# One core, a small language-model layer: the v copy ahead of k's exponential on ScalarE, and k's subtraction ahead of statistics and logits on VectorE

## The diff under test

On ScalarE, the copy of v out of PSUM (scaled by the first norm's factor) is issued between q's and k's exponential, in place of behind the normalized rows. On VectorE, in odd steps, k's maximum is followed by a wait for it and by k's subtraction; the statistics and the logits come behind it. At the old place of the subtraction, behind the wait for statistics and logits, there is now a memset of a tile of 128x2, `last_denom`.

```diff
@@ scalar: sequence(p, a, half)
                     if live(t + 1, TILES):
                         q_exp(t + 1, np_, nb, 1 - j)
+                        v_copy(t + 1, nb, 1 - j)
                         k_exp(t + 1, nb, 1 - j)
                     if j == 0 and live(p - 2):
                         wait(act, s_slots[a], 16 * 2 * TOP * (half - 1))
                         normalize_second(p - 2, a)
-                    if live(t + 1, TILES):
-                        v_copy(t + 1, nb, 1 - j)
                     if live(t + 1, TILES):
                         qT_copy(t + 1, 1 - j)
@@ vector: odd(p, a)
                 if more:
                     subtract_max(t + 1, 0, ps_q, q_prime, 0, s_qT, s_qs)
                     head_max(t + 1, ps_k, 1, s_k)
+                    step.wait()
+                    subtract_max(t + 1, 0, ps_k, k_prime, 1, s_c, s_ks)
                 if live(p + 2):
                     stats_of(p + 2, stats)
                 if live(p - 1):
                     stats_of(p - 1, stats2)
                 if live(p - 2):
                     read_logits(p - 2)
                 step.wait()
                 if live(p - 2):
                     dve.wait_ge(s_lgr, p - 1)
-                if more:
-                    subtract_max(t + 1, 0, ps_k, k_prime, 1, s_c, s_ks)
+                nc.vector.memset(last_denom[:, :], 0.0)
                 if live(p + 2):
                     moments_of(a, stats, moments, s_mom)
```

## The program it belongs to

```python
x = layernorm(h)
q, k, v = split(x @ w_qkv.T)                  # per head; q is scaled by 64 ** -0.5
q_prime = exp(q @ proj.T - max_over_features) # the same for k_prime
context = einsum('sf,sd->fd', k_prime, v)     # per chunk of 128 tokens and head
D_inv   = 1 / (q_prime @ k_prime.sum(0) + 1e-4)
h = h + ((q_prime @ context) * D_inv) @ w_out.T + b_out
x = layernorm(h)
gates = softmax(x @ Wg + bg)                  # the two largest choose and weigh the experts
h = h + sum_of_two(w * (relu(x @ W1[e] + b1[e]) @ W2[e] + b2[e]))
```

## Baseline

| | before |
|---|---|
| median of 3 runs | 405.99 us (405.57 to 406.38) |
| profiled execution, its own time | 406.87 us |
| its span in the profile | 405.0 us |
| mean granted TensorE clock, share of full | 0.952 |
| busy: TensorE, VectorE | 335.8 us (83%), 316.5 us (78%) |
| busy: ScalarE, GpSimd | 248.9 us (61%), 252.3 us (62%) |
| VectorE busy from 140 to 180 us of the span | 34.35 of 40 us |
| TensorE busy from 140 to 180 us | 35.99 of 40 us |
| ScalarE busy from 140 to 180 us | 29.27 of 40 us |
| ScalarE idle ahead of k's exponential, for k's subtraction, 60 to 210 us | 27.0 us in 24 steps |
| VectorE idle ahead of q's maximum, for the q product, 60 to 210 us | 8.5 us in 12 steps |
| k's exponentials, first to last start | 32.6 to 218.2 us |

### One profiled run, no edit

One profiled execution on the slowest core, in us unless ns is written; L12 is line 12 of the kernel. 1 busy time (PEld: TensorE's weight loads), 2 busy tenths in 40 slices (PEclk: granted clock), 3 DMA queues, 4 the chain that ended last, 5 costly groups with the idle time before them and its releaser, 6 DMA issues. The chain is left out here.

```text
span 405.0 us, 11659 instructions
## 1 busy us (share of the span) xinstructions
PE 335.8 (83%) x2966; PEld 289.5 (71%) x2966; DVE 316.5 (78%) x1191; ACT 248.9 (61%) x664; POOL 252.3 (62%) x552
## 2 busy tenths in 40 slices
PE   1948999999889898898998885999999999999100
PEld 0725777777677676676676784999999999999000
DVE  7586888888898888988898798887877777777064
ACT  2325777777766677767777463567767767767100
POOL 5021144877888877888877878866766666667300
PEclk9995999999999999999999999899999999999755
DMA  5085510000000000000002123322222222221398
GB/s 146 31 228 142 148 42 21 32 29 16 20 28 31 32 30 15 15 29 29 29 25 59 39 74 100 108 77 72 79 74 71 76 75 69 76 75 42 97 316 236
DMA packets 39375, 29.69 MB, mean 73 GB/s; under 512 B 4749, under 2 KB 35816, under 8 KB 39336
## 3 DMA queue, kind: packets, MB, share of 16 engines
q1 hardware_dynamic: 28568, 16.60, 15.3%
q0 software_dynamic: 4352, 9.45, 6.8%
q10 hardware_dynamic: 6416, 3.20, 2.8%
HBM read 16.50 MB, written 12.73 MB: 72 GB/s over the span
## 5 line engine op out<-in xcount | busy, mean ns | idle before, releaser
L678 POOL DMA_INDIRECT y_dram<-heads_out,place x72 | 73.6, 1023 | 23.4 <-issue 17.0
L654 POOL DMA_INDIRECT slots_dram<-rows,row_id x64 | 63.6, 994 | 19.4 <-issue 19.4
L826 ACT ACTIVATE k_prime<-ps_out,b_T 128x128 f32<-128x128 f32 x108 | 31.9, 366 | 20.8 <-PE ps_out L1551 20.8
L743 ACT ACTIVATE k_prime<-k_prime,rstd 128x512 f32<-128x512 f32 x32 | 23.1, 722 | 32.6 <-DVE k_prime L954 32.6
L826 ACT ACTIVATE k_prime<-ps_q,b_T 128x128 f32<-128x128 f32 x108 | 31.8, 366 | 17.0 <-PE ps_q L1551 17.0
L1561 PE MATMUL ps_vc<-w_tile,k_prime 128*128 128x128 f32 x288 | 38.3, 276 | 3.4 <-ACT k_prime L826 3.3
L1561 PE MATMUL ps_oy<-w_tile,k_prime 128*128 128x128 f32 x288 | 39.0, 279 | 1.7 <-ACT k_prime L826 1.7
L1551 PE MATMUL ps_out<-sT,w_tile 128*128 128x128 f32 x288 | 39.0, 279 | 0.0
L1277 DVE COPY w_tile<-w_all 128x640 f32 x72 | 37.4, 520 | 1.8 <-issue 0.5
L1561 PEld LDWEIGHTS ps_vc<-w_tile,k_prime 128*128 128x128 f32 x288 | 35.0, 192 | 3.9 <-ACT k_prime L826 3.9
L1455 PE MATMUL ps_out<-context,qT 128*128 128x130 f32 x256 | 37.3, 289 | 0.5 <-ACT context L761 0.3
(11 more groups left out here) (263 smaller groups left out, 897.1 us busy)
## 6 DMA issues: line engine op xcount, KB each, us to landing
qkv_rows<-slots_dram SPq DMA_DIRECT2D x72, 72.0 KB, 1.9
w_all<-in_L_ffn_W SPq DMA_DIRECT2D x1, 2048.0 KB, 14.2
w_all<-in_L_ffn_W SPq DMA_DIRECT2D x8, 256.0 KB, 4.7
y_first<-y_dram SPq DMA_DIRECT2D x8, 256.0 KB, 5.7
y_second<-y_dram SPq DMA_DIRECT2D x8, 256.0 KB, 5.8
out<-y_first ACTq DMA_DIRECT2D x8, 256.0 KB, 5.6
y_dram<-heads_out,place POOLq DMA_INDIRECT x72
slots_dram<-rows,row_id POOLq DMA_INDIRECT x64, 2.3
```

What stands on the lines that cost most here:

```text
L654: nc.gpsimd.indirect_dma_start(slots_dram[:, :], bass.IndirectOffsetOnAxis(row_id[:, place_of(p, a), j, k:k + 1], 0), rows[:, place_of(p, ...
L678: nc.gpsimd.indirect_dma_start(y_dram[:, :], bass.IndirectOffsetOnAxis(place[:, a, :], 0), y[:, a, :], None).then_inc(s_placed[a], 16)
L743: nc.scalar.activation(k_prime[:, a, :], k_prime[:, a, :], ACT.Exp, scale=rstd[:, b, a:a + 1])\
L826: last = nc.scalar.activation(hT[:, a % 2, c, :], ps_up[a % 2][0][:, c * P:c * P + P], ACT.Relu, bias=b1_T[:, bass.ds(experts[0] * FC + c, ...
```

## On the chip

The edit cost 0.79% of the run time.

The kernel after takes 409.42 us (median of 9 runs, 407.7 to 410.1) against 405.9 us before (10 runs): the ratio is 1.0079, with a 95% interval of 1.0061 to 1.0096. It is slower by 3.5 us. (A ratio here is taken over the fast runs with its interval and is not the quotient of the two medians.) The profiled execution of the kernel after was the longest of its runs, 411.77 us with a span of 409.6 us, so its trace is used here for the lengths of single steps more than for the total.

The account below looks back on a forecast made before the run. The prediction took the attention stage as bound by VectorE, running nearly without a pause. Even steps' 3.5 us and odd steps' 2.2 us made 5.7 us of loss, 411.7 us, shaded to 411.2 for overlap; range 406.8 to 414.5.

Parts of the forecast that it names:

- The even step: Attention stage: v copy ahead starts k's exponential about 0.46 us later, delaying rows, transpose and q product; 3.5 us for 10 steps.
- Steps behind a turn of the loop: Even steps in attention where VectorE is some 0.4 us later already; they should lose almost nothing.
- The odd step's context product: Odd attention steps: without the copy behind the exponential it comes some 0.5 us earlier, but ranks still wait for VectorE's mask.
- The forecast's rival: Odd steps: context product's earlier start leads the next step, 0.2 us in 13 pairs beyond losses, 403.5 us; faster 0.09.
- That v no longer follows the rows brings nothing, since the context product stands behind the q product: Even steps in attention: removing the v copy from behind the normalized rows was to gain nothing.
- VectorE's longer order: Odd attention steps: same VectorE work plus an exposed wait and a tiny memset, 0.17 us in 13 steps, 2.2 us.
- The memset: Tiny memset on VectorE in odd steps, estimated at 0.06 to 0.1 us, within the 0.17 us a step.

## Review

### Why the prediction was right in its direction and too high by half

The change made the kernel slower by 3.5 us (405.9 to 409.42 us). The forecast was 5.7 us of loss, shaded to 5.2 (411.2 us). The main cause is VectorE's half of the change, k's subtraction put directly behind k's maximum in odd steps: alone it took 408.58 us against 405.83, and 12 odd steps of the steady stretch became 2.7 us longer. ScalarE's half, the v copy ahead of k's exponential, costs 2.6 us in 12 even steps and gives 2.5 us back in the odd ones; alone it took 404.84 us against 405.83, no difference that can be told. Over the steady steps the two halves, +0.12 and +2.76 us each by itself, come to 2.9 us, and both together measured 3.05.

The even step, forecast at 3.5 us: right in its mechanism, and 0.9 us too high. k's exponential waited behind a v copy that waited for the v product, 0.35 us in one step of the trace and 0.0 to 0.4 in others, and normalized rows, transpose, q product and q's maximum followed. It happened in 9 of 12 steps, by 0.3 us in most, which is 2.6 us. Steps behind a turn of the loop lost nothing, as forecast. With the copy of the even steps alone put back, even steps fell from 66.82 to 64.30 us in 12.

The odd step's context product, forecast to come 0.5 us earlier and to gain nothing because of the mask: right. With the change it started 0.31 us behind the start of the q product in place of 0.89, and TensorE then waited 0.82 us for the mask. The forecast's rival, that this earlier start leads the next step by 0.2 us, did not come true: with VectorE's half in place, the early v copy of odd steps made neither kind of step shorter (149.42 against 149.50 us in 24 steps).

"That v no longer follows the rows brings nothing, since the context product stands behind the q product": this step failed, and it is what made the sum too high. The product did stand behind the q product in TensorE's order, but ScalarE released it. Before, the context product of an odd step started 0.14 us behind the end of the v copy, and 0.39 us behind the start of the q product; without the v copy there it was 0.31 us. The embedding product behind it waits for another ScalarE copy, of the transposed rows out of the PSUM tile that it writes. That copy stood behind the v copy too, and the embedding product started 0.14 us behind its end, 0.75 us behind the start of the context product; without the v copy there it was 0.62 us. The two make the 0.2 us by which VectorE's sum behind the embedding product came earlier in 11 of 12 odd steps (in six of them it waited 0.26 us in place of 0.46). In the twelfth, both copies had already ended 0.8 us and more ahead of their products, and it gained nothing. With ScalarE's half alone the 12 odd steps were 2.5 us shorter, and as much with only the even steps' copy moved; 0.3 us of it are two pauses of the kernel before.

VectorE's longer order, forecast at 0.17 us in 13 steps or 2.2 us: right in kind, measured 2.71 us in 12 steps. The steady part is 0.18 us in each step. Of it 0.12 us is the wait: the subtraction started 0.72 us behind the start of k's maximum, where the statistics, which don't wait for it, had started 0.60 us behind it. With one sequence's statistics run between the maximum and its subtraction, most odd steps were 0.13 us shorter, and 12 together 1.57 us, though the whole time fell by less (2.2 us above the kernel before in place of 2.75). The memset was given a share of the price that the steps don't show: added alone it lengthened most odd steps by 0.01 to 0.02 us. That kernel's whole time was 2.0 us longer (407.44 against 405.44), nearly all of it outside the steady steps and for a reason that isn't known, so totals alone would not clear the memset. What the forecast lacked are pauses of 0.12 to 0.35 us ahead of q's subtraction in four of the 12 steps, 0.9 us in all. They show in every kernel with VectorE's half and not in the kernel before, which has two pauses of 0.17 us at another operation that the others lack; the memset alone has one, and ScalarE's half alone has none. No run tells their cause.

So the forecast left out a gain of 2.5 us and took the even steps 0.9 us too high; that VectorE's order was 0.5 us too low, and that some tenths of the loss lie outside the steady steps, brought it nearer to the measured time by luck.

The Trainium skill, page "VectorE: DVE Perf Modes", section "The DRAIN you can't avoid", says that a semaphore behind each of several chained operations costs nothing extra over one behind the last. What cost time here is another thing, a wait on the operation directly ahead: 0.72 us from start to start with it, 0.60 without.

The wait for k's subtraction was the largest idle time of ScalarE (27.0 us in 24 steps), and taking it away in odd steps brought nothing: the exponential's result is first used by a context product whose own followers wait for VectorE's mask.

### What to carry to other kernels

On an engine whose work sets the pace, another order leaves the operations as they are, but a wait on the operation directly ahead adds to their time; an independent operation put between the two was worth 0.13 us a step here. Ahead of moving a copy in front of a chain, compare the end of its producer with the end of the chain's own input: in an even step ScalarE idled 0.49 us for v's product, and the exponential then started 0.35 us behind its own input. Ask also what the moved operation had been holding up behind its old place, on its own engine as well: here the copy two places behind it released the embedding product, and its earlier end, with the context product's, paid back nearly the whole price. That one product stands behind another in an engine's order doesn't say which of them, or which copy, releases it last: compare its start with the ends of all that it waits for.

### What the runs showed of the hardware

In the profiled executions TensorE's granted clock fell to half, 1.2 of 2.4 GHz, in short stretches where the attention stage hands over to the experts, and how many there were differed from kernel to kernel. From the busy time by stretches, with columns PE, PEld, DVE, ACT, POOL, granted clock, DMA share and GB/s, the kernel before:

```profile
226.00:246.00 20.00, 16.08 (x147) 15.55 (x147) 18.05 (x101) 12.27 (x43) 16.32 (x29) 1.00 0.18 54
246.00:270.00 24.00, 20.47 (x165) 19.88 (x164) 19.59 (x77) 12.83 (x47) 19.04 (x30) 0.93 0.35 102
```

The kernel after, and with ScalarE's part alone:

```profile
226.00:246.00 20.00, 17.39 (x146) 16.33 (x146) 15.90 (x89) 10.65 (x38) 16.09 (x34) 0.91 0.19 56
246.00:270.00 24.00, 19.71 (x146) 18.91 (x145) 19.45 (x87) 12.13 (x44) 18.08 (x28) 0.86 0.33 97
```

```profile
226.00:246.00 20.00, 16.15 (x147) 15.43 (x146) 17.78 (x99) 12.03 (x42) 16.16 (x32) 1.00 0.17 54
246.00:270.00 24.00, 20.05 (x176) 19.55 (x175) 20.66 (x84) 14.03 (x52) 19.93 (x30) 1.00 0.35 106
```

Twice the missing share of the clock times the stretch is the time at half clock: 3.4 us before (0.07 of 24 us), 3.6 and 6.7 us after, and none with ScalarE's part alone. Ahead of them, from 216 to 226 us, TensorE was busy 7.70 of 10 us before, 8.45 after and 7.97 with ScalarE's part alone, at full clock in all three. An output product of 8 matmuls in the stretch took 2.02 us at half clock (at 231.38 in the kernel after) and 1.11 at full. From the start of the last tile's q maximum to the end, the profiled executions took 189.8 us before, 190.9 after and 187.9 with ScalarE's part alone, so this may move a time by one or two microseconds. At the start of the stage the clock rose to full at 38.7 us of the span before, but at 41.4 us with the even steps' copy alone and at 41.3 us with the memset alone, in the profiled executions. None of this is the cause of the measured loss: the other runs of the kernel after had mean clocks of 0.951 to 0.958, like the 0.952 of the profiled execution before, and took 407.7 to 410.1 us.
